# Slots and scatter of a finished block's row ids moved in front of the centring and folding of the next samples

### What is the reference?

```python
h = einsum('bfh,kh->bfk', frames, D)              # DCT
h = h + attn(layernorm(h), ...)                   # 8 heads, scores over 32 frames
x = layernorm(h)
mem = jnp.sum(x[..., 0][..., None] > BINS, axis=-1)   # expert of each row, 0..7
out = jnp.zeros(...)
for k in range(8):
    sel = (mem == k)[:, None]
    out = out + sel * (x @ W[k])
h = h + out
```

### Which lines change?

In a block's body, VectorE makes the slots of block i-1 ahead of the centring and the scaling of block i+1 instead of after them; GpSimd scatters the row ids of block i-1 ahead of the scale and the first two folds of block i+1 instead of after them. A second, identical definition of `expert_low` is dropped. TensorE's, ScalarE's and the DMA queue's programs stay as they are.

```diff
@@ GpSimd
             def body(i, nxt, first, second):
                 put_scales(i, first)
+                if not first:
+                    scatter_ids(i - 1, second)
                 if nxt:
                     pool.wait_ge(scale_put, i + 1)
                     z_scale(i + 1)
                     for t in range(2):
                         fold_tile(i + 1, t, False)
-                if not first:
-                    scatter_ids(i - 1, second)
@@ VectorE
-            def expert_low(e):
-                at = e * 2 * EW
-                dve.wait_ge(we_high, e + 1)
-                dve.tensor_tensor(we[:, at + EW:at + 2 * EW], we_raw[:, e, 1, :], we[:, at:at + EW],
-                                  ALU.subtract).then_inc(we_low, 1)
-
             def body(i, nxt, first, second):
                 if first:
                     value_weight()
+                else:
+                    slots(i - 1, second)
                 if nxt:
                     centre(i + 1, False)
                 if first:
                     value_weight_low()
                 if nxt:
                     scale_rows(i + 1)
-                if not first:
-                    slots(i - 1, second)
```

### What does the profiler show before the change?

The page is one execution under the profiler, slowest core; times in us unless marked ns, Lnnn a source line. Parts: engine busy times, 40 slices in busy tenths (PEclk is TensorE's granted clock), DMA queues, the critical chain, the costliest instruction groups (busy, mean ns, idle before and its releaser), DMA issues. The chain is left out here.

```text
span 1490.2 us, 31827 instructions
## 1 busy us (share of the span) xinstructions
PE 1330.2 (89%) x12062; PEld 1087.3 (73%) x12063; DVE 756.2 (51%) x1695; ACT 477.8 (32%) x821; POOL 436.8 (29%) x638
## 2 busy tenths in 40 slices
PE   3899798989898989898999998998999846999997
PEld 3677676767686878777777777787877735788776
DVE  5346262626262736354545445363734366665654
ACT  3442424242424243333424242424243341111111
POOL 3112222222222221213122231222222034566554
PEclk9799999999999999999999999999999977999999
DMA  9130303030303031312304040403012343444443
GB/s 208 40 49 23 57 22 57 20 59 19 58 21 56 28 49 38 39 49 28 66 11 77 7 70 12 65 25 52 31 18 50 115 142 94 158 149 151 154 146 104
DMA packets 52144, 97.50 MB, mean 65 GB/s; under 512 B 13886, under 2 KB 14270, under 8 KB 52106
## 3 DMA queue, kind: packets, MB, share of 16 engines
q1 hardware_dynamic: 34290, 60.18, 20.1%
q0 software_dynamic: 13712, 35.86, 7.7%
q10 hardware_dynamic: 4104, 0.93, 0.5%
HBM read 49.96 MB, written 35.82 MB: 58 GB/s over the span
## 5 line engine op out<-in xcount | busy, mean ns | idle before, releaser
L1182 PE MATMUL qk_out<-frames_t_high,wqk_high 128*128 128x512 f32 (+1 forms) x640 | 254.6, 398 | 1.4 <-DVE wqk_low L845 1.4
L1182 PE MATMUL qk_out<-frames_t_high,wqk_low 128*128 128x512 f32 (+1 forms) x640 | 252.7, 395 | 0.0
L1182 PE MATMUL qk_out<-frames_t_low,wqk_high 128*128 128x512 f32 (+1 forms) x640 | 252.0, 394 | 0.0
L1182 PE MATMUL row_out<-w_ffn_halves,z_t_high 128*128 x568 | 184.5, 406 | 5.0 <-issue 1.6
L924 DVE TENSOR_REDUCE score_max<-scores 128x8 f32<-128x256 f32 x64 | 26.6, 416 | 265.2 <-PE scores L1299 265.2
L1182 PEld LDWEIGHTS qk_out<-frames_t_high,wqk_low 128*128 128x128 f32 (+1 forms) x640 | 117.2, 183 | 32.0
L1182 PEld LDWEIGHTS qk_out<-frames_t_high,wqk_high 128*128 128x128 f32 (+1 forms) x640 | 117.1, 183 | 32.0 <-DVE wqk_low L845 1.8
L1182 PEld LDWEIGHTS qk_out<-frames_t_low,wqk_high 128*128 128x128 f32 (+1 forms) x640 | 117.5, 184 | 31.1
L516 POOL TENSOR_TENSOR prob<-prob,prob_scale 128x256 f32<-128x256 f32 x64 | 39.5, 617 | 336.6 <-DVE prob_scale L936 336.6
L1299 PE MATMUL scores<-k_features,q_features 128*32 128x32 f32 x4096 | 54.4, 211 | 85.0 <-issue 79.3
L1182 PEld LDWEIGHTS row_out<-w_ffn_halves,z_t_high 128*128 128x128 f32 x568 | 103.4, 190 | 29.2 <-issue 9.8
(11 more groups left out here) (210 smaller groups left out, 2696.4 us busy)
## 6 DMA issues: line engine op xcount, KB each, us to landing
h_rows<-h SPq DMA_DIRECT2D x64, 257.5 KB, 2.6
samples<-in_x SPq DMA_DIRECT2D x64, 128.0 KB
w_ffn_halves<-in_L_ffn_W SPq DMA_DIRECT2D x8, 1024.0 KB, 7.1
samples<-in_x SPq DMA_DIRECT2D x64, 120.0 KB
q_features<-v SPq DMA_DIRECT2D x66, 96.0 KB
k_features<-v SPq DMA_DIRECT2D x66, 96.0 KB
gathered<-h_rows,index_now POOLq DMA_INDIRECT x71, 3.4
out<-result,index_now POOLq DMA_INDIRECT x71, 2.9
```

What stands on the lines that cost most here:

```text
L1182: last = pe.matmul(out_ap, w, m, start=start and n == 1, stop=stop and n == 3 * len(pairs), skip_group_check=not (start and stop))
```

### What were the times without the change?

| | before |
|---|---|
| time, median of 3 | 1497.99 us (1493.21 to 1504.2) |
| profiled execution: time, span | 1492.04 us, 1490.2 us |
| PE busy | 1330.2 us (89%) |
| DVE busy | 756.2 us (51%) |
| ACT busy | 477.8 us (32%) |
| POOL busy | 436.8 us (29%) |
| mean granted clock of PE | 0.946 |

### What happened to the run time?

Change in run time: -5.8%.

The change makes the kernel faster by 5.8%: 1409.76 us (median of 4 runs, 1408.53 to 1410.54) against 1497.33 us; ratio 0.9419, 95% interval 0.9394 to 0.9444. The forecast was 1517 us, the wrong way.

The account below looks back on a forecast made before the run. The prediction took TensorE to set the pace in the steady blocks. No gain plus one 1.35 us stall in each of 14 blocks, 19 us, gave 1498 + 19 = 1517 us, range 1504 to 1531.

Parts of the forecast that it names:

- Nothing is added or removed and the moved work is on no path, so the gain is near nothing: Steady blocks: the change only reorders work that is off the path where it stands, so the gain is near nothing.
- TensorE sets the pace, its products follow each other without a gap: Steady blocks: TensorE sets the pace with gapless products, while VectorE and GpSimd have long idle stretches.
- the queue's own: Gap before the score matmuls: takes up what is left of the stall, leaving 1498 us; within 1% given 0.39.
- Centring 3.0 us later, one stall of 1.35 us a block, 19 us: Centring waits for rank product and slots, delaying square and q eviction; TensorE stalls 1.35 us in 14 blocks, 19 us.
- the lower shift of 2.6 us: Low end of the centring delay, 2.6 to 3.4 us, said to give 14 to 24 us of stall in all.
- The scatter beside the centring could add to the stall: The scatter's indirect DMAs, now falling beside VectorE's centring, could add to the stall; no size given.

### Why was the prediction wrong?

The main cause of the 88 us is the place of the scatter. Before, GpSimd issued its four indirect DMAs 6.8 to 2.9 us ahead of the score stage, and TensorE then stopped among the 256 short score matmuls: 77.5 us of gaps without a releaser over part one, against 9.5 us once the last of the four was issued 19 us ahead. On another chip, moving nothing but the scatter to behind the scores took the kernel from 1517.48 to 1405.11 us (ratio 0.926); moving nothing but VectorE's slots made it 1529.44 us (1.007).

- **Nothing is added or removed and the moved work is on no path, so the gain is near nothing: the failed step.** The prediction read the order of the engines' programs and the semaphores between them. The scatter has no semaphore with the scores, so its place was taken to be free, apart from a risk to the centring. In fact it cost 68.0 us of idle TensorE and a further 27.7 us of slower work (worked out as the rest: 85.0 - 68.0 + 10.7), some 15 of them among the scores and 12.6 outside them, where products right behind the scores ran at half clock.
- **TensorE sets the pace, its products follow each other without a gap.** True of the feature products, not of the block: the score stage took 8.5 us where it needs 2.43. The waits of the block before the change showed 4.7 us of "issue" there; the prediction named this gap, but as the queue's own, which might take up a stall. A wait without a releaser in the busiest engine's stream was the largest thing to be had, and the prediction asked neither what caused it nor whether other blocks looked the same: it is 8.5 us in the second block of the loop and 2.1 in the last, though both run the same instructions.
- **Centring 3.0 us later, one stall of 1.35 us a block, 19 us.** The slots need the rank product, centring then waits for the slots, ScalarE's square for centring, the q eviction for the square, and TensorE for the eviction. This mechanism was right, the size too large: centring began 1.40 us behind the start of the rank product, not 1.7; the slots took 0.93 us, not 1.1 to 1.4; the stall was 0.8 us, 10.7 us in 14 blocks. With the slots alone moved the kernel was 12 us slower, so this term stands, inside the gain. (By the same sum the lower shift of 2.6 us gives 13 us and not 14.)
- **The scatter beside the centring could add to the stall.** It did not visibly: the second part of the centring, four passes, took 2.73 us before and after.
- **The clock, which the prediction left out.** It was full until the gaps and 0.50 behind them. The Trainium skill, "TensorE: Matmul & The Clock Gate", section "HAM oscillation — how this bites in real kernels", describes a kernel whose TensorE waits once in each round of its loop and is throttled again each time. The trace agrees: a drop in every looped block but the last in the kernel before (granted clock 0.50 from 620 to 623 us in one of them), none in the looped blocks of the kernel after (1.00).

What stays open is how the scatter reaches TensorE. One indirect DMA 6.8 us ahead has no effect (961.0 us for 15 blocks), with four 6.8 to 2.9 us ahead they take 1058.3 us, four 10.6 to 6.4 us ahead still leave 29.8 us of gaps, and four plain DMAs of the same bytes, which end 5.0 us ahead, slow the scores by about 1 us a block (975.7 us). So number and distance count. The kind is not shown to: in the later blocks of the loop the plain four and the indirect four that end 5.5 us ahead leave score stages of 3.3 and 3.5 us. Nor is it explained why the gaps shrink from block to block at an unchanged distance (8.5 us in the loop's second block, 4.7 in its sixth, 2.1 in its last). From the loop's second block on, no transfer of instructions overlaps these gaps, as one does each of the three gaps (9.5 us) that remain, and no data move in the gaps of the block at 614 us (DMA share 0.00). Which resource is shared was not isolated; more indirect DMAs of fewer rows, at one fixed distance, were not tried. The Trainium skill, "DMA: Bandwidth & Descriptors", section "SWDGE vs HWDGE vs iDMA", says that GpSimd software writes the descriptors of such DMAs to rings in on-chip memory; no run here shows whether that writing or the completions of the transfers are at work.

### What carries over to other kernels?

Idle time with no releaser ("issue") inside a stream of short matmuls is a lead, not a constant: compare its length from block to block, see whether a transfer of instructions lies in it, and look at what GpSimd issued in the microseconds ahead. Four indirect DMAs without any dependence on the stage came with 2 to 8.5 us of it in each block of the loop from the second on; put such a scatter well ahead of or behind bursts of short matmuls (issued 19 us ahead of the stage, or 15 us behind it, it left no gap in the looped blocks from the second on; 3 us ahead it did in each). Before costing a move by the semaphore chain alone, ask also what the moved work ran beside.

### What did the runs show of the hardware?

- A burst of 256 score matmuls with their 256 weight loads, none waiting, took 2.43 us when nothing disturbed it, and up to 14 us (176.0 to 190.1) in a block before.
- Gaps of 9.2 to 9.5 us in all remain in the kernels whose steady blocks have none: in the scores of the second block and of the loop's first (1.9 to 2.3 us each) and of the last block (5.3 us), whose code is not the loop's or runs in it for the first time. A transfer of instructions overlaps each (in the kernel after, 0.9 to 1.2 us each, starting at 179.5, 246.0 and 1088.7 us); in the gaps of the loop's other blocks, in the kernel before, there is none.
- Stops of TensorE of a few us cost more than themselves: 68.0 us of gaps came with 27.7 us of slower work, of which 12.6 lay outside the score stages; right behind one of them products ran at the lower clock level and took 0.42 us each instead of 0.28.
- With the scatter behind the scores instead of ahead of them, TensorE waited once 4.6 us and once 2.3 us in early blocks, and in the steady ones no longer than before outside the scores.
